# Another order and more places for the first loads, with small work moved to GpSimd, in a two-layer float32 kernel

### What does this kernel compute?

```python
def _L0_cond_ref(x, language_ids, W, Wr, A, B):          # x 8x256x1024, W 1024x1024, Wr 8x1024, A 8x16x1024, B 8x1024x16
    base = jnp.einsum('btd,od->bto', x, W)
    logits = jnp.einsum('btd,ed->bte', x.astype(jnp.float32), Wr.astype(jnp.float32))
...
    bias = jax.nn.one_hot(tgt, E, dtype=logits.dtype) * LANG_BIAS
...
    logits = logits + bias[:, None, :]
    topw, topi = jax.lax.top_k(logits, TOP_K)
    weights = jax.nn.softmax(topw, axis=-1)
    gates = jnp.sum(jax.nn.one_hot(topi, E, dtype=weights.dtype) * weights[..., None], axis=-2)
...
    h = jnp.einsum('btd,erd->bter', x, A)
    lora_out = jnp.einsum('bter,bte,eor->bto', h, gates, B)
    return base + SCALING * lora_out

def _L1_cond_ref(x, adapter_ids, weight):                # weight 16x1024x1024
    w = weight[adapter_ids]
    return jnp.einsum('bsi,boi->bso', x, w)

x = x + _L0_cond_ref(x, itok_B_0_7, L0_cond_W, L0_cond_Wr, L0_cond_A, L0_cond_B)
x = x + _L1_cond_ref(x, itok_B_0_15, L1_cond_weight)
```

### Which lines change?

The first two x tiles come ahead of A, two of their four DMAs from SyncE's queue and two from ScalarE's. The first seven items of the list of loads have places of their own (three of the raw buffer and four in the ring, which is unused at that time), and the three places of the raw buffer are then used in turn by the later ones. VectorE turns x 0 and x 1 ahead of A. The conversions of the language ids and the scaling of the bias move from VectorE to GpSimd, ahead of its first `add_ones`, and so do the first three of the four S3, between `add_ones` of the last W tiles. The identity matmuls go from 44 to 32 ahead of the features, and from 12 to 8 behind them. C21 and C12 are handled as before.

```diff
--- before.py
+++ after.py
@@ -29,8 +29,8 @@
     LANG_BIAS = 5.0
     SCALING = 2.0
     GATE_STEPS = 10
-    WARM = 44
-    FILL = 12
+    WARM = 32
+    FILL = 8
     assert ER == P and M == 8 and T == 2 * P and SPANS == 2 and HALF == HM * P
 
 
@@ -66,17 +66,20 @@
     RAW1 = 5
     EARLY = 9
     EARLY_TURNS = 8
-    LOADS = ([("a",)] + [x_item(0, 0, t) for t in range(XT)] + [("w", m) for m in range(HM)] +
-             [x_item(0, 1, t) for t in range(XT)] + [("w", m) for m in range(HM, M)] + [("b",)] +
+    LOADS = ([x_item(0, 0, 0), x_item(0, 0, 1), ("a",), x_item(0, 0, 2), x_item(0, 0, 3)] +
+             [("w", m) for m in range(HM)] + [x_item(0, 1, t) for t in range(XT)] + [("w", m) for m in range(HM, M)] + [("b",)] +
              [x_item(1, h, t) for h in range(2) for t in range(XT)])
     N_LOADS = len(LOADS)
-    SLOT = {item: k % RAW for k, item in enumerate(LOADS)}
+
+
+    FRONT = 7
+    SLOT = {item: k if k < FRONT else (k - FRONT) % RAW for k, item in enumerate(LOADS)}
     for n in range(NW1):
-        SLOT["w1", n] = (N_LOADS + n) % RAW if n < EARLY else (n - EARLY + RAW) % RAW1
+        SLOT["w1", n] = (N_LOADS - FRONT + n) % RAW if n < EARLY else (n - EARLY + RAW) % RAW1
     ALL_LOADS = LOADS + [("w1", n) for n in range(NW1)]
     TURN_AT = {item: k for k, item in enumerate(ALL_LOADS)}
     FILLS, BEFORE = {}, {}
-    for s in range(RAW1):
+    for s in range(FRONT):
         here = [item for item in ALL_LOADS if SLOT[item] == s]
         for k, item in enumerate(here):
             FILLS[item] = k + 1
@@ -277,7 +280,7 @@
 
         logits, top, hot1, hot2, gates = (scratch(k) for k in range(5))
 
-        raw_loaded = [sem(f"raw_loaded{s}") for s in range(RAW1)]
+        raw_loaded = [sem(f"raw_loaded{s}") for s in range(FRONT)]
         wr_loaded = sem("wr_loaded")
         lang_loaded = sem("lang_loaded")
         adapters_loaded = sem("adapters_loaded")
@@ -388,16 +391,24 @@
         def l1_bank(o):
             return banks[:, (o + 4) % 8, :]
 
+        def fill(engine, item, rows, parts=range(Q)):
+            s = SLOT[item]
+            for c in parts:
+                engine.dma_start(raw_tile(s)[c * S:(c + 1) * S, :].rearrange("p (q j) -> p q j", q=Q),
+                                 rows[:, :, c * DQ:(c + 1) * DQ]).then_inc(raw_loaded[s], 16)
+
+        def rows_of(item):
+            if item[0] == "a":
+                return a_rows[:, :].rearrange("(q s) d -> s q d", s=S)
+            if item[0] == "x":
+                t0 = item[1] * 2 * HALF + item[2] * HALF + item[3] * P
+                return x_rows[t0:t0 + P, :].rearrange("(q s) d -> s q d", s=S)
+            return w0.rearrange("(q m s) d -> m s q d", m=M, s=S)[item[1]]
+
         block = ctx.enter_context(nc.Block())
 
         @block.sync
         def _(sp):
-            def fill(item, rows):
-                s = SLOT[item]
-                for c in range(Q):
-                    sp.dma_start(raw_tile(s)[c * S:(c + 1) * S, :].rearrange("p (q j) -> p q j", q=Q),
-                                 rows[:, :, c * DQ:(c + 1) * DQ]).then_inc(raw_loaded[s], 16)
-
             def load(item):
                 if BEFORE[item]:
                     sp.wait_ge(transposed, TURN_AT[BEFORE[item]] + 1)
@@ -405,23 +416,20 @@
                     for c in range(Q):
                         sp.dma_start(raw_tile(SLOT[item])[c * S:(c + 1) * S, :].rearrange("p (e f) -> p e f", e=E // Q),
                                      b_pairs[c]).then_inc(raw_loaded[SLOT[item]], 16)
-                elif item[0] == "a":
-                    fill(item, a_rows[:, :].rearrange("(q s) d -> s q d", s=S))
-                elif item[0] == "x":
-                    t0 = item[1] * 2 * HALF + item[2] * HALF + item[3] * P
-                    fill(item, x_rows[t0:t0 + P, :].rearrange("(q s) d -> s q d", s=S))
-                else:
-                    fill(item, w0.rearrange("(q m s) d -> m s q d", m=M, s=S)[item[1]])
+                else:
+                    fill(sp, item, rows_of(item))
 
             def load_w1(n):
                 item = ("w1", n)
-                if BEFORE[item]:
+                if BEFORE[item] in LOADS[:FRONT]:
+                    sp.wait_ge(steps, product_end(1, 3))
+                else:
                     sp.wait_ge(transposed, TURN_AT[BEFORE[item]] + 1)
-                else:
-                    sp.wait_ge(steps, product_end(1, 3))
-                fill(item, w1_rows[bass.ds(ids[n // M] * D, D), :].rearrange("(q m s) d -> m s q d", m=M, s=S)[n % M])
-
-            for item in LOADS:
+                fill(sp, item, w1_rows[bass.ds(ids[n // M] * D, D), :].rearrange("(q m s) d -> m s q d", m=M, s=S)[n % M])
+
+            for item in LOADS[:2]:
+                fill(sp, item, rows_of(item), (0, 1))
+            for item in LOADS[2:]:
                 load(item)
             sp.wait_ge(adapters_loaded, 16)
             ids = [sp.value_load(adapters[0:1, r:r + 1], min_val=0, max_val=NA - 1) for r in range(NB)]
@@ -437,6 +445,11 @@
             nc.gpsimd.affine_select(out=ident[:], in_=ident[:], compare_op=ALU.not_equal, fill=1.0, base=0,
                                     pattern=[[-1, P]], channel_multiplier=1).then_inc(consts, 1)
             pool.wait_ge(consts, 3)
+            nc.gpsimd.tensor_copy(iota_f[:], iota_i[:]).then_inc(setup, 1)
+            pool.wait_ge(lang_loaded, 16)
+            nc.gpsimd.tensor_copy(lang_f[:], lang_i[:]).then_inc(setup, 1)
+            pool.wait_ge(setup, 3)
+            nc.gpsimd.tensor_scalar(bias[:], bias[:], LANG_BIAS, None, ALU.mult).then_inc(setup, 1)
 
             def add_ones(item):
                 m = item[1] % M
@@ -454,6 +467,16 @@
                     pool.wait_ge(t2_done, t)
                 nc.gpsimd.tensor_tensor(half_x(0, t, 0), half_x(1, t, 0), half_x(0, t, 0), ALU.subtract)\
                     .then_inc(t1_done, 1)
+
+            def make_s3(r):
+                pool.wait_ge(transposed, TURN_AT["w", HM + r] + 1)
+                pool.wait_ge(lo_done, PIECE_AT["wt", r] + 1)
+                if r == 0:
+                    pool.wait_ge(t2_done, XT)
+                else:
+                    pool.wait_ge(s2_done, r)
+                a11, a21 = quarter_w(7, r), quarter_w(5, r)
+                nc.gpsimd.tensor_tensor(a11, a11, a21, ALU.subtract).then_inc(s3_done, 1)
 
             for m in range(HM):
                 add_ones(("w", m))
@@ -465,6 +488,7 @@
             make_t1(3)
             for r in range(1, HM):
                 add_ones(("w", HM + r))
+                make_s3(r - 1)
 
             def make_s1(r):
                 pool.wait_ge(gate_steps, GATE_STEPS)
@@ -658,24 +682,18 @@
                 nc.vector.tensor_tensor(w1_dest(n, 1), w1_turn(n).rearrange("p (m f) -> p m f", m=M),
                                         w1_dest(n, 0).bitcast(F32), ALU.subtract).then_inc(w1_ready, 1)
 
+            turn(x_item(0, 0, 0))
+            turn(x_item(0, 0, 1))
+            low(("xt", 0))
             turn(("a",))
-            turn(x_item(0, 0, 0))
             dve.wait_ge(wr_loaded, Q * 16)
             nc.vector.transpose(fac[:, :, ER:ER + S], wr_raw.rearrange("p (m j) -> p m j", m=M)).then_inc(fac_done, 1)
-            turn(x_item(0, 0, 1))
-            low(("xt", 0))
-            dve.wait_ge(consts, 3)
-            nc.vector.tensor_copy(iota_f[:], iota_i[:]).then_inc(setup, 1)
-            dve.wait_ge(lang_loaded, 16)
-            nc.vector.tensor_copy(lang_f[:], lang_i[:]).then_inc(setup, 1)
+            low(("xt", 1))
             turn(x_item(0, 0, 2))
+            turn(x_item(0, 0, 3))
             dve.wait_ge(setup, 2)
             nc.vector.tensor_tensor(bias[:], iota_f[:].unsqueeze(1).to_broadcast([P, NB, E]),
                                     lang_f[:].unsqueeze(2).to_broadcast([P, NB, E]), ALU.is_equal).then_inc(setup, 1)
-            low(("xt", 1))
-            dve.wait_ge(setup, 3)
-            nc.vector.tensor_scalar(bias[:], bias[:], LANG_BIAS, None, ALU.mult).then_inc(setup, 1)
-            turn(x_item(0, 0, 3))
             low(("xt", 2))
             turn(("w", 0))
             low(("xt", 3))
@@ -698,18 +716,16 @@
             turn(("w", 4))
             low(("x", 0, 6, 2))
             make_t2(0, 3)
-            make_s3(0)
-            make_s2(0)
             turn(("w", 5))
             low(("x", 0, 6, 3))
-            make_s3(1)
+            make_s2(0)
+            turn(("w", 6))
+            low(("u", 6, 0))
             make_s2(1)
-            low(("u", 6, 0))
-            turn(("w", 6))
-            make_s3(2)
+            turn(("w", 7))
+            low(("u", 6, 1))
             make_s2(2)
-            low(("u", 6, 1))
-            turn(("w", 7))
+            dve.wait_ge(s3_done, HM - 1)
             make_s3(3)
             make_s2(3)
             low(("u", 6, 2))
@@ -818,6 +834,8 @@
 
         @block.scalar
         def _(act):
+            for item in LOADS[:2]:
+                fill(act, item, rows_of(item), (2, 3))
```

### What does the profiler show before the change?

One profiled execution on the slowest core, in us unless ns is written; L12 is line 12 of the kernel. 1 busy time (PEld: TensorE's weight loads), 2 busy tenths in 40 slices (PEclk: granted clock), 3 DMA queues, 4 the chain that ended last, 5 costly groups with the idle time before them and its releaser, 6 DMA issues.

```text
span 400.9 us, 5961 instructions
## 1 busy us (share of the span) xinstructions
PE 395.0 (99%) x1920; PEld 334.2 (83%) x1920; DVE 312.7 (78%) x404; ACT 170.8 (43%) x231; POOL 61.5 (15%) x88
## 2 busy tenths in 40 slices
PE   8999999999999999999999999999999999999996
PEld 8989878888889988888888888888888888888884
DVE  2899999998358477419787985998999999999800
ACT  1453342764220142435345443556456565556411
POOL 1015202200000100000200122221414123222000
PEclk9999999999999999999999999999999999999999
DMA  7969520133376300005693899999899999999221
GB/s 186 232 203 221 148 68 0 53 106 105 97 223 205 108 0 2 1 0 171 146 271 149 209 277 298 255 251 281 240 277 276 267 279 265 271 260 243 70 80 52
DMA packets 76401, 68.60 MB, mean 171 GB/s; under 512 B 6962, under 2 KB 75090, under 8 KB 75858
## 3 DMA queue, kind: packets, MB, share of 16 engines
q1 hardware_dynamic: 51584, 47.21, 48.1%
q10 hardware_dynamic: 24786, 21.01, 17.3%
HBM read 53.51 MB, written 14.68 MB: 170 GB/s over the span
## 4 chain that ended last, share of the span: by engine, by line
PE 86%; DVE 7%; DMA 3%; SPq 2%; issue 1%; POOL 0%; ACT 0%; DVEq 0%
PE banks L1204 14%; PE banks L1203 14%; PE banks L1205 14%; PE banks L1106 11%; PE banks L1107 11%; PE banks L1108 11%; PE banks L1099 4%; SPq L398 2%; DVE weights L514 2%; DVE turned_w_f L502 2%; DMA raw<-in_L_cond_W_dram 2%; PE banks L1118 2%; PE banks L1117 2%; PE banks L1119 2%; DVE tokens_f L502 1%; DMA raw<-in_x_dram 1%
## 5 line engine op out<-in xcount | busy, mean ns | idle before, releaser
L1106 PE MATMUL banks<-ring,weights 128*128 128x512 f32 x192 | 75.1, 391 | 0.5 <-DVE weights L514 0.5
L973 ACT ACTIVATE weights<-weights_f 128x1024 fp32r<-128x1024 f32 x44 | 46.6, 1061 | 52.2 <-DVE weights_f L652 51.0
L1203 PE MATMUL banks<-weights,tokens 128*128 128x512 f32 x176 | 68.5, 389 | 0.0
L1205 PE MATMUL banks<-weights,tokens 128*128 128x512 f32 x176 | 68.5, 389 | 0.0
L1204 PE MATMUL banks<-weights,tokens 128*128 128x512 f32 x176 | 68.5, 389 | 0.0
L445 POOL TENSOR_TENSOR raw<-raw,ident 128x128 f32<-128x128 f32 x50 | 33.6, 672 | 218.0 <-DMA raw<-in_L_cond_weight_dram 193.5
L652 DVE STREAM_TRANSPOSE weights_f<-raw 128x1024 f32<-128x1024 f32 x42 | 51.6, 1231 | 3.9 <-POOL raw L445 3.3
L658 DVE TENSOR_TENSOR weights<-weights_f,weights 128x1024 fp32r<-128x1024 f32 x44 | 53.1, 1206 | 0.2 <-ACT weights L973 0.2
L1107 PE MATMUL banks<-tokens,weights 128*128 128x512 f32 x128 | 49.8, 389 | 0.0
L1108 PE MATMUL banks<-ring,turned_w 128*128 128x512 f32 x128 | 49.8, 389 | 0.0
L1106 PEld LDWEIGHTS banks<-ring,weights 128*128 128x128 f32 x192 | 36.1, 188 | 8.4 <-DVE weights L514 0.9
(11 more groups left out here) (121 smaller groups left out, 633.5 us busy)
## 6 DMA issues: line engine op xcount, KB each, us to landing
raw<-in_L_cond_weight_dram SPq DMA_DIRECT2D x168, 128.0 KB, 5.5
ring_f<-in_L_cond_weight_dram SPq DMA_DIRECT2D x88, 128.0 KB, 5.5
raw<-in_x_dram SPq DMA_DIRECT2D x64, 128.0 KB, 3.3
out_dram<-sums ACTq DMA_DIRECT2D x32, 256.0 KB, 6.3
x_kept<-stage ACTq DMA_DIRECT2D x24, 256.0 KB, 3.9
raw<-in_L_cond_W_dram SPq DMA_DIRECT2D x32, 128.0 KB, 3.3
tokens_f<-x_kept ACTq DMA_DIRECT2D x1, 1024.0 KB, 7.8
turned_w_f<-x_kept ACTq DMA_DIRECT2D x1, 1024.0 KB, 9.7
```

The source lines that it names most:

```text
L973: nc.scalar.activation(w1_dest(n, 0), w1_turn(n).rearrange("p (m f) -> p m f", m=M), ACT.Copy)\
L1106: nc.tensor.matmul(ps, u_hi, x_hi, start=first and k == 0, stop=False, skip_group_check=True)
L1203: nc.tensor.matmul(l1_bank(o), x_hi, w_hi, start=m == 0, stop=False)
L1205: mm = nc.tensor.matmul(l1_bank(o), x_lo, w_hi, start=False, stop=m == M - 1)
```

### What were the times without the change?

| | us |
|---|---|
| median of 3 executions | 402.97 (402.62 to 403.85) |
| the profiled execution's own time | 402.69 |
| its span in the profile | 400.9 |
| TensorE (PE) busy | 395.0 (99%) |
| VectorE (DVE) busy | 312.7 (78%) |
| ScalarE (ACT) busy | 170.8 (43%) |
| GpSimd (POOL) busy | 61.5 (15%) |

### What was predicted before the run?

The prediction took TensorE to bound the kernel: product 1 starting 3.1 to 3.8 us earlier plus 0.4 us of wait removed ahead of product 6 gave about 3.5 us, hence 399.5 us, between 398.7 and 400.9.

### Faster or slower?

Run time stayed within half a per cent, down by 0.25%.

The changed kernel takes 401.93 us (median of 12, 401.50 to 402.98) against 403.03 us (median of 12, 402.62 to 403.85) of the kernel before. The ratio is 0.9975, 95% interval 0.9967 to 0.9982: about 1.1 us faster by the medians. The forecast was 399.5 us with a range of 398.7 to 400.9; its direction was right, the measured time lies above its range, and its gain of 3.5 us was three times too large.

What follows compares the result with a forecast made beforehand.

Steps and rivals of the forecast that it cites:

- Step 1: Front up to product 6: TensorE bounds it, so the end moves by product 1's earlier start plus the 0.47 us wait.
- the wait of 0.47 us ahead of product 6: TensorE ahead of product 6: this wait goes because VectorE is ready first, counted as 0.4 us of gain.
- Step 2: Start of product 1: 3.1 to 3.8 us earlier than 23.90, from fewer identity matmuls and an earlier first W tile.
- the time to the first W tile's low part: VectorE ahead of product 1: ten operations of about 1.2 us, short transpose, bias; about 15 us, done at 20.1 to 20.8.
- step 3: VectorE ahead of product 6: moving three S3 of 0.7 us to GpSimd saves some 2 us less waits for GpSimd.
- the sixteen identity matmuls: TensorE ahead of product 1: removing them at 0.237 us each saves 3.8 us, so product 1 could start at 20.1.
- strongest way to the other side: Loads no faster, or GpSimd's S3 delays ones and S2: product 6 waits 4 us or more, 403.5 or over; slower 0.03.
- Step 4: Everything behind product 6, layer 1's weight loads included: started by TensorE's steps, so it shifts with them, about 3.5 us.

### Why the forecast had the direction and missed the size

The main cause of the measured gain is not the one that the forecast built on. What ended earlier is VectorE's chain up to the last low part of S2, for which TensorE waits ahead of product 6: at 52.41 us for 53.71. Of these 1.3 us the new order and places of the loads brought 0.2 (the turn behind the W tiles starts at 28.02 for 28.20), and the rest came because three of the four S3 went to GpSimd. With that move as its only change the kernel before took 401.98 us for 403.09 (ratio 0.9971); the changed kernel took 401.93. The changed kernel with the S3 put back on VectorE took 403.73 us, though it kept the reordered loads and the fewer identity matmuls.

**Step 1, that TensorE alone bounds the front.** This was the wrong start of the sum. The forecast took the wait of 0.47 us ahead of product 6 as a small extra that would go, and counted the earlier start of product 1 in full. But a wait there means that VectorE's chain ends last at that place. For the forecast gain of 3.5 us the last low part of S2 had to be done some 3.4 us before 53.71; the forecast took VectorE to be ready there without a sum for that chain. When the changed kernel had its S3 put back on VectorE, product 1 still started 1.33 us earlier than before (22.57), but the wait ahead of product 6 grew to 1.79 us and product 6 started no earlier than before (53.91 for 53.82).

**Step 2, the start of product 1.** The forecast said 3.1 to 3.8 us earlier; measured were 1.15 us. Two of its terms were mis-sized. The one that decided is the time to the first W tile's low part: about 15 us from the first x tile on, waits included. The first transpose came even sooner than estimated (4.91 us for 5.3 to 5.5), but then followed 17.8 us: 14.6 us of work, in twelve operations of about 1.2 us and not ten, and 3.2 us of waits (1.14, 0.31, 0.55, 0.81 and 0.35). The first three of these waits are for loads, 2.0 us; the last two are for GpSimd (step 3). The other term is the sixteen identity matmuls, priced at 3.8 us: TensorE was through with them at 21.05 us, 2.85 us earlier than before, and then waited 1.70 us for VectorE. So even without that wait product 1 would not have started at 20.1, the earliest time of the forecast. The price was that of the matmuls in the fill, and the first ones of all run at another rate, as two windows of 3 us of the changed kernel show (stretch and its length; TensorE busy with its records; granted clock; DMA share; GB/s):

```profile
2.00:5.00 3.00, 3.00 (x15) 1.00 0.99 256
8.00:11.00 3.00, 3.00 (x29) 1.00 1.07 226
```

The identity matmuls run at half the rate at first, though the column of the granted clock reads 1.00 in both. The rate doubled at about 7 us here, at 6.5 in the profile of the kernel before, and already between 5 and 6 in those of the changed kernel with the S3 put back and with the old rotation in layer 1. So what such a matmul costs differs from execution to execution.

The loads set the W tiles: the DMA engines were busy with a share of 1.00 and moved 217 GB/s, 203 before, and from the first turn at 4.91 to the landing of the fourth W tile at 24.7 they brought eight tiles of 0.5 MB, one each 2.5 us. Two queues and more places let the issues run ahead, but the data only at first: the second W tile landed at 18.90 us for 20.21 before, the third at 22.47 for 22.21, and the last DMA of the fourth W tile took 9.28 us from its issue and landed at 24.7 us, where before it had landed at 24.1. That the loads don't speed up on two queues was also what the forecast named as its strongest way to the other side, at a price of 4 us and more ahead of product 6; it came true at a smaller price. When half of two x tiles was not loaded, the fourth W tile was turned 2.0 us earlier and product 1 started at 21.57. The Trainium skill, in DMA: Bandwidth & Descriptors, section "Issuing engines are not separate DMA queues", says that DMAs started by several engines run on the same 16 DMA engines and that a second issuer only saves issue time; the share of 1.00 and the later landing here agree.

**Step 3, small work moved to GpSimd costs nothing.** The forecast priced neither the length of the bias work on GpSimd nor its place, and took the three moved S3 to save VectorE some 2 us, less waits for GpSimd that got no number. The timeline of GpSimd in the changed kernel:

```profile
15.79 1.28 POOL L452 TENSOR_SCALAR bias<-bias 128x64 f32<-128x64 f32 x1 [5.25 <-DVE bias L695]
17.15 0.46 POOL L458 TENSOR_TENSOR ring_f<-ring_f,ident 128x128 f32<-128x128 f32 x1
18.90 1.40 POOL L458 TENSOR_TENSOR ring_f<-ring_f,ident 128x128 f32<-128x128 f32 x1 [1.30 <-DMA ring_f<-in_L_cond_W_dram]
```

The scaling of the bias, 0.18 us on VectorE, lasted 1.28 us on GpSimd, from just after VectorE began a subtraction of 1.22 us (15.62) to just after it ended; the first W tile's ones stood behind it, which is VectorE's wait of 0.81 us. No run put the bias work alone back on VectorE, so what it cost in the end is not shown. The same addition of ones lasts 0.46 us when VectorE doesn't subtract, and 1.40 us when it does. The other way round it shows too: VectorE's operations of 128x512 last 0.93 us for 0.68 when they meet the end of an S3 on GpSimd (41.05 to 42.35) or the addition of ones behind it (42.31 to 43.23):

```profile
41.97 0.93 DVE L538 TENSOR_TENSOR ring<-weights_f,ring 128x512 fp32r<-128x512 f32 x1
42.83 0.94 DVE L594 TENSOR_TENSOR sums<-turned_w_f 128x512 f32<-128x512 f32 x1
...
49.20 0.68 DVE L590 TENSOR_TENSOR turned_w_f<-turned_w_f 128x512 f32<-128x512 f32 x1
```

Between the turn at 28 us and the last low part of S2 ten such operations were stretched in the changed kernel, three in the kernel before. So the moved S3 saved VectorE 1.1 us in that stretch (24.4 us for 25.5), not the 2 us of the forecast; against the changed kernel with the S3 put back, which had seven stretched and took 26.0 us, it was 1.6 us. The Trainium skill, in SBUF — State Buffer, section "Who interferes with whom", says that the pair of ports that VectorE and GpSimd share is the only contention among the engines and that it is an exclusive lock. These rows agree as far as that the two engines' operations hold each other up, and that GpSimd's end just behind VectorE's subtraction; they don't show which port it is.

**Step 4, everything behind shifts with TensorE's steps.** This was nearly right, with one hole. Up to 172 us the gain of 1.30 us was kept whole. In layer 1 the changed kernel lost 0.9 us of it: the time from the turn of the gated terms to the last copy was 225.03 us for 224.13. Taking seven items off the list that shares three places also rotated the places of layer 1's first tiles. Tile 11 now followed tile 8 and no longer tile 7 in its place, and tile 8 is turned late, behind two low parts of x; the load was issued at 226.38 us instead of some 223.2 (224.52 before, less 1.3), VectorE waited 3.88 us for it, and TensorE ran dry at 266 us. With the old rotation put back the kernel took 401.33 us; with the new one put into the kernel before 403.52 us. With half of two x tiles not loaded, the changed kernel took 400.52 us with executions up to 403.3 under the new rotation, and 399.73 us with none above 400.2 under the old one. The intervals of these pairs overlap or, for the kernel before, hold 1, so the size, some 0.4 to 0.8 us, is less certain than the mechanism. Of four profiles with the new rotation all have VectorE waiting 3.6 to 4.3 us for tile 11 and three have a gap on TensorE; of four with the old one none has such a wait for tile 11, or a gap.

Put together by medians: the S3 moved, -1.1 us; the new front with the old rotation, another -0.65 (401.33 for 401.98); the new rotation, +0.6. With one tile's worth less to load and the old rotation 399.73 us were measured, close to the forecast of 399.5, though even there product 1 started at 21.90, 2.0 us earlier than before and not 3.1 to 3.8, and product 6 at 51.22, 2.6 us earlier.

What stays open is how much the S3 alone give in each execution: by medians it is 1.1 us. Product 6 started at 53.38 with the S3 moved, and at 53.82 and 54.31 in two profiles of kernels that have the old first part, so it came 0.4 to 0.9 us earlier. How the wait ahead of product 6 varies from execution to execution was not measured.

### What carries over to other kernels?

A wait of half a microsecond ahead of a stage on a busy engine is no rounding: it says that another chain ends last there, and an earlier start gains nothing until that chain is shortened too; follow it back and shorten both. Before an earlier issue is counted as an earlier landing, look at the share of the DMA engines in that stretch: near full, as here, a second issuing queue and more places brought the fourth W tile no sooner, and 0.5 MB less ahead of it did. And when a list that deals out buffer places by its index is changed, compare for every later item which item it now waits for, far behind the edit too.

### What did the runs show of the hardware?

A gap of 1.83 us on TensorE in a stretch that was otherwise full was followed by some 3.5 us at a granted clock of 0.50 (the lower level of 1.2 GHz), and the gap and what came behind it cost 3.7 us together. A gap of 0.66 us cost 0.9 us in the changed kernel, and one of 0.98 us 1.2 us in the kernel before with the new rotation; the granted clock behind both stayed at 1.00. At the start, the granted clock read 1.00 while the identity matmuls still ran at half their later rate (15 records in 3 us, then 29). GpSimd's scaling of 128x64 elements took 1.28 us beside a subtraction on VectorE, seven times VectorE's own 0.18 us for the same; the record begins inside the subtraction and ends just behind it. With a share of 1.00 the DMA engines brought a tile of 0.5 MB each 2.5 us.
